# Attention in one step: all value matmuls in the first gap, all 128x128 matmuls in the second

## The chip, the core and the metric

The kernel runs on one core of a Trainium2 chip. TensorE (PE) multiplies, with its weight loads in rows of their own (PEld); VectorE (DVE), ScalarE (ACT) and GpSimd (POOL) work on its results; SyncE (SP) issues transfers. The engines run their own instruction streams in order and meet at semaphores. The metric is the device time of one execution in microseconds; lower is better.

## What is computed

Four layers, each a cross attention and a feed-forward stage, both behind a layer norm without weights and added to `x`. `x` and the context are 32 x 128 tokens of width 128 in fp32; the attention has 16 heads of 8. The feed-forward stages are mixtures of experts and are not touched.

```python
x = x + L0_xattn(layernorm(x), ctx, ctx, Wq, bq, Wk, bk, Wv, bv, Wo, bo)   # causal mask
x = x + L0_ffn(layernorm(x), ...)
x = x + L1_xattn(...)        # no mask
x = x + L1_ffn(...)
x = x + L2_xattn(...)        # the mask that is an input
x = x + L2_ffn(...)
x = x + L3_xattn(...)        # rotary positions, no mask
x = x + L3_ffn(...)
# an attention, per batch entry of 128 queries and 128 keys:
attn = softmax(where(mask, einsum('bhqd,bhkd->bhqk', q, k) * scale, NEG))
out = einsum('bhqk,bhkd->bhqd', attn, v).transpose(0, 2, 1, 3).reshape(B, S, HID) @ Wo.T + bo
```

## The kernel before

Each layer runs `project` (layer norm, queries, keys, values), `attend`, and a feed-forward stage. `attend` is called four times, in stages that the profile shows from 56.6, 419.3, 835.6 and 1156.1 us. It works on tiles t = 0 to 31, one batch entry each, in a software pipeline of 38 steps: every engine has one loop over i, and in a step works on different tiles.

A tile goes through these parts. *Scores*: four jobs (n = 0 to 3), each four heads in one PSUM bank of 128x512, by a matmul on 32 rows of the array (L370); the layers with masks add mask matmuls (L384, L386). DVE takes the row maximum of each job (`maximum`, L481), POOL splits the maxima into two bf16 parts (L571, L573), and PE transposes them (L444, a 128x128 matmul into `mt_turned`), which ACT copies to `mt` (L541). *Turned scores*: the same products with keys on the partitions, again four jobs (L379), from which a small bf16 matmul on 32 rows subtracts the maximum (L414, the corrections); ACT takes the exponential (`exponentials`, L523) into `pt`. *Values*: `values(t, f)` multiplies eight heads with the values, by matmuls on 32 columns of the array, four side by side (L423), for one half f of the heads, into `pv`. Each half is 16 instructions, since an fp32 matmul runs in two passes. ACT copies `pv` to `pvs` (`pv_copy`, L531), PE transposes it `back` (L451, two 128x128 matmuls), DVE divides by the sums (L492, L496) into `an`, PE transposes that into `at` (L465), ACT copies it (L552), PE multiplies with the output weights into `y` (L471, one 128x128 matmul in two passes), and DVE adds it to `x` (L506) and takes the statistics for the next norm (L510).

PE's `fill(s, st, half)` issues two score jobs of tile s and two turned jobs of tile st side by side, on the four groups of 32 rows. A step has two fills, and so two gaps between them:

```
fill 0 | values half 1 (t=i-3), transpose of the maxima (i-1), two transposes back (i-4)
fill 1 | values half 0 (t=i-3), transpose of the normalised tile (i-4), output product (i-5)
```

The score jobs take turns in three banks, the turned jobs in three others, so job n waits for the maximum or the exponential of job n - 3. Bank 6 holds `pv`, `at` and `mt_turned`; bank 7 holds `back` and `y`. The order on each engine is that of the code below; the waits are written out by hand.

Of the kernel before, what the change touches and what calls it, by code (L numbers as in the profile page):

```python
# [17 lines left out]
ALU = mybir.AluOpType  # L18
ACT = mybir.ActivationFunctionType
# [3 lines left out]
NT = 32  # L23
T = NT * P
GT = 4
# [299 lines left out]
def attend(nc, c, layer, own):  # L325
# [11 lines left out]
    pv = c.bank[6][:, 0:2 * P].rearrange("p (a q) -> p a q", a=2)  # L337
    at = c.bank[6][:, 2 * P:3 * P]
    mt_turned = c.bank[6][:, 3 * P:3 * P + P // 2].bitcast(BF16)
    back = c.bank[7][:, 0:2 * P]  # L340
    y = c.bank[7][:, 2 * P:3 * P]
# [4 lines left out]
    def live(t):  # L346
        return 0 <= t < NT
# [7 lines left out]
    with nc.Block() as block:  # L355
# [6 lines left out]
        def _(pe):  # L362
# [64 lines left out]
            for i in range(LAST):  # L427
                fill(i, i - 2, 0)

                if live(i - 3):  # L430
                    t = i - 3
                    pe.wait_ge(vx_ready, t + 1)
                    pe.wait_ge(exp_ready, 4 * t + 2)
                    if t >= 1:
                        pe.wait_ge(pv_ready, 2 * t)
                    if t >= 2:
                        pe.wait_ge(at_ready, t - 1)
                    values(t, 1)
                if live(i - 1):
                    t = i - 1  # L440
                    pe.wait_ge(parts_ready, t + 1)
                    if live(i - 5):
                        pe.wait_ge(at_ready, i - 4)
                    nc.tensor.transpose(mt_turned, c.parts[:, t % 2, :], c.identb[:]).then_inc(mt_psum, 1)  # L444
                if live(i - 4):
                    t = i - 4
                    pe.wait_ge(pv_ready, 2 * t + 2)
                    if t >= 2:
                        pe.wait_ge(x_ready, t - 1)
                    for f in range(2):  # L450
                        last = nc.tensor.transpose(back[:, f * P:(f + 1) * P], pvs[:, t % 2, f, :], c.ident[:])  # L451
                    last.then_inc(back_psum, 1)
                fill(i, i - 2, 1)

                if live(i - 1):
                    pe.wait_ge(mt_ready, i)
                if live(i - 3):
                    t = i - 3
                    pe.wait_ge(exp_ready, 4 * t + 4)
                    pe.wait_ge(pv_ready, 2 * t + 1)  # L460
                    values(t, 0)
                if live(i - 4):
                    t = i - 4
                    pe.wait_ge(n_ready, t + 1)
                    nc.tensor.transpose(at, an[:, t % 2, :], c.ident[:]).then_inc(at_psum, 1)  # L465
                if live(i - 5):
                    t = i - 5
                    pe.wait_ge(at_ready, t + 1)
                    if t >= 1:
                        pe.wait_ge(x_ready, t)  # L470
                    nc.tensor.matmul(y, at_sb[:, t % 2, :], wo, start=True, stop=True).then_inc(y_psum, 1)  # L471

        @block.vector
        def _(dve):

            def maximum(t, n):
                job, r = 4 * t + n, SCORE_ROWS[n]
                dve.wait_ge(scores, job + 1)
                if n == 0 and t >= 2:
                    dve.wait_ge(parts_ready, t - 1)  # L480
                nc.vector.reduce_max(m[:, t % 2, 4 * r:4 * r + 4],  # L481
                                     score_bank[job % 3].rearrange("p (h k) -> p h k", h=4), AX).then_inc(maxed, 1)

            heads = back.rearrange("p (h e) -> p h e", h=H)
            for i in range(LAST + 1):
                if live(i):
                    maximum(i, 0)
                    maximum(i, 1)
                if live(i - 4):
                    u = i - 4  # L490
                    dve.wait_ge(back_psum, u + 1)
                    nc.vector.reciprocal(rd[:, u % 2, :], heads[:, :, HD]).then_inc(rd_ready, 1)  # L492
                    dve.wait_ge(rd_ready, u + 1)
                    if u >= 2:
                        dve.wait_ge(at_psum, u - 1)
                    nc.vector.tensor_tensor(an[:, u % 2, :].rearrange("p (h d) -> p h d", h=H), heads[:, :, 0:HD],  # L496
                                            rd[:, u % 2, :].rearrange("p (h a) -> p h a", a=1).to_broadcast([P, H, HD]),
                                            ALU.mult).then_inc(n_ready, 1)
                if live(i):
                    maximum(i, 2)  # L500
                    maximum(i, 3)
                if live(i - 5):
                    t = i - 5
                    dve.wait_ge(y_psum, t + 1)
                    dve.wait_ge(bo_added, t // GT + 1)
                    nc.vector.tensor_tensor(c.x[:, t, :], c.x[:, t, :], y, ALU.add).then_inc(x_ready, 1)  # L506
                if live(i - 6):
                    t = i - 6
                    dve.wait_ge(x_ready, t + 1)
                    nc.vector.bn_stats(c.stats0[:, t, :], c.x[:, t, :]).then_inc(stats_ready, 1)  # L510

            dve.wait_ge(stats_ready, NT)
            moments(nc, c, dve, half_mean, links)

        @block.scalar
        def _(act):
# [6 lines left out]
                nc.scalar.activation(pt[:, t % 2, 4 * r:4 * r + 4, :].rearrange("p h q -> p (h q)"), turned_bank[job % 3],  # L523
                                     ACT.Exp, scale=scale).then_inc(exp_ready, 1)

            def pv_copy(t, f):
                n = 2 - f
                act.wait_ge(pv_psum, 2 * t + n)
                if t >= 2:
                    act.wait_ge(back_psum, t - 1)  # L530
                nc.scalar.activation(pvs[:, t % 2, f, :], pv[:, f, :], ACT.Identity).then_inc(pv_ready, 1)  # L531

            for i in range(LAST):
                if live(i - 2):
                    exponentials(i - 2, 0)
                if live(i - 1):
                    t = i - 1
                    act.wait_ge(mt_psum, t + 1)
                    if t >= 2:
                        act.wait_ge(st_psum, 4 * (t - 2) + 4)  # L540
                    nc.scalar.activation(mt[:, t % 2, :], mt_turned, ACT.Identity).then_inc(mt_ready, 1)  # L541
                if live(i - 3):
                    pv_copy(i - 3, 1)
                if live(i - 2):
                    exponentials(i - 2, 1)
                    exponentials(i - 2, 2)
                if live(i - 4):
                    t = i - 4
                    act.wait_ge(at_psum, t + 1)
                    if t >= 2:  # L550
                        act.wait_ge(y_psum, t - 1)
                    nc.scalar.activation(at_sb[:, t % 2, :], at, ACT.Identity).then_inc(at_ready, 1)  # L552
                if live(i - 3):
                    pv_copy(i - 3, 0)
                if live(i - 2):
                    exponentials(i - 2, 3)
            load_table(nc, c, ACT.Sqrt)
# [1460 lines left out]
```

## Time and profile before

| | |
|---|---|
| median of three runs | 1609.66 us (1603.33 to 1609.8) |
| the profiled execution | 1602.56 us, its span 1600.6 us |
| PE busy | 1272.1 us, 79% of the span |
| the four `attend` stages | 181.30, 163.20, 224.90 and 166.90 us |
| mean granted clock of TensorE | 0.860 |

All rows come from the one profiled execution. A line number is that of the code above; a busy row of PE says that a matmul was in flight, and in the timeline instructions that follow each other closely are merged (x and a count), with the start of the first and the time to the end of the last. Square brackets give the idle time ahead of an instruction and what ended it.

### The profile page before, as it was taken

The page shows a single profiled execution, that of the slowest core. Times are in us where ns is not written, and L with a number is a line of the kernel's source. Part 1 is how long each engine was busy: PE and PEld are TensorE (multiplying, and loading weights), DVE is VectorE, ACT ScalarE, POOL GpSimd, SP SyncE. Part 2 cuts the span into 40 slices and gives each one's busy share as a digit, 9 for nine tenths or more (in the row PEclk, how much of TensorE's full clock was granted, in tenths as well). Part 3 has the DMA queues.
Part 4 walks back from the last instruction along what each step waited for, and adds up shares of the span by engine and source line. Part 5 has one row for each costly group of instructions (what it writes and reads, how often), then busy time and mean ns, then how long its engine had stood idle before and what let it go on. Part 6 is the DMA issues. An engine that isn't in the chain of part 4 may idle for free. (4 is left out here: it accounts for less than half of the span.)

```text
span 1600.6 us, 38656 instructions
## 1 busy us (share of the span) xinstructions
PE 1272.1 (79%) x13623; PEld 793.1 (50%) x13624; DVE 924.9 (58%) x2265; ACT 639.6 (40%) x1604; POOL 552.9 (35%) x1109
## 2 busy tenths in 40 slices
PE   3999986998999972699379999966699996864640
PEld 2566655665555552477245555534355555433420
DVE  6566655556677754244564555548657766494324
ACT  1266652222366641355123444431046664442210
POOL 2144412001255412503322334201635422646860
PEclk9799995999899985799688999988879996985555
DMA  5000002800000030212100000010000002142329
GB/s 182 1 3 3 3 2 73 250 1 1 1 2 3 2 157 26 76 54 82 41 1 2 2 2 2 3 54 1 0 2 2 2 2 64 40 171 43 53 36 262
DMA packets 84301, 68.46 MB, mean 43 GB/s; under 512 B 10608, under 2 KB 80048, under 8 KB 82992
## 3 DMA queue, kind: packets, MB, share of 16 engines
q1 hardware_dynamic: 75952, 56.88, 11.5%
q0 software_dynamic: 8192, 9.45, 3.1%
q8 instruction: 103, 1.69, 0.4%
q14 instruction: 54, 0.44, 0.1%
HBM read 42.00 MB, written 24.30 MB: 41 GB/s over the span
## 5 line engine op out<-in xcount | busy, mean ns | idle before, releaser
L481 DVE TENSOR_REDUCE a_m<-psum 128x4 f32<-128x512 f32 x512 | 329.7, 686 | 252.4 <-PE psum L386 99.0
L523 ACT ACTIVATE a_pt<-psum 128x512 f32<-128x512 f32 x512 | 307.2, 601 | 243.0 <-PE psum L414 243.0
L370 PE MATMUL psum<-h_kbd,h_qT 32*128 32x512 f32 x1024 | 323.5, 682 | 23.7 <-PEq L184 21.6
L379 PE MATMUL psum<-h_qbd,h_kT 32*128 32x512 f32 x1024 | 309.8, 659 | 0.0
L423 PE MATMUL psum<-a_pt,v_x 128*32 128x128 f32 x4096 | 165.6, 280 | 2.5 <-ACT a_pvs L531 2.1
L571 POOL CAST max_parts<-a_m 128x16 bf16<-128x16 f32 x128 | 25.1, 196 | 397.5 <-DVE a_m L481 397.5
L414 PEld LDWEIGHTS psum<-a_mt,minus_sb 32*128 32x128 bf16 x2048 | 85.4, 94 | 86.9 <-issue 72.1
L370 PEld LDWEIGHTS psum<-h_kbd,h_qT 32*128 32x128 f32 x1024 | 90.4, 194 | 71.1 <-issue 43.8
L423 PEld LDWEIGHTS psum<-a_pt,v_x 128*32 128x32 f32 x4096 | 96.9, 109 | 30.0 <-issue 4.4
L414 PE MATMUL psum<-a_mt,minus_sb 32*128 32x128 bf16 x2048 | 109.5, 217 | 0.0
L379 PEld LDWEIGHTS psum<-h_qbd,h_kT 32*128 32x128 f32 x1024 | 86.6, 188 | 3.9 <-issue 2.4
L386 PE MATMUL psum<-mask_sb,ident_rows 32*128 32x512 bf16 x1024 | 81.6, 384 | 0.0
L312 PE MATMUL psum<-ident_sb,p_xn 128*128 128x128 f32 x128 | 21.6, 295 | 72.6 <-DVE p_xn L201 72.5
L1337 DVE TENSOR_TENSOR e_hb<-psum,w_b 128x512 f32<-128x512 f32 x48 | 33.2, 692 | 66.8 <-PE psum L1282 66.1
L531 ACT ACTIVATE a_pvs<-psum 128x128 f32<-128x128 f32 x256 | 69.7, 272 | 2.2 <-PE psum L423 2.1
L595 POOL TENSOR_SCALAR h_kbd<-h_kT,head_of 128x512 f32<-128x512 f32 x96 | 65.2, 692 | 0.0
L595 POOL TENSOR_SCALAR h_qbd<-h_qT,head_of 128x512 f32<-128x512 f32 x96 | 65.2, 692 | 0.0
L1231 POOL DMA_INDIRECT v_sb<-slots_y,w_slot x32 | 30.5, 953 | 94.1 <-DMA slots_y<-e_y 84.9
L541 ACT ACTIVATE a_mt<-psum 128x128 bf16<-128x128 bf16 x128 | 35.4, 277 | 68.1 <-PE psum L444 67.0
L312 PEld LDWEIGHTS psum<-ident_sb,p_xn 128*128 128x128 f32 x128 | 16.4, 150 | 89.5 <-DVE p_xn L201 52.9
L386 PEld LDWEIGHTS psum<-mask_sb,ident_rows 32*128 32x128 bf16 x1024 | 34.2, 94 | 52.0 <-issue 38.0
L584 POOL COPY v_x<-v_sb 128x64 f32<-128x64 f32 x256 | 52.0, 236 | 15.2 <-PE psum L423 15.2
(262 smaller groups left out, 2597.2 us busy)
## 6 DMA issues: line engine op xcount, KB each, us to landing
sum_rows<-zero_row SPq DMA_DIRECT2D x1, 8320.0 KB, 37.1
end_sums<-sum_rows SPq DMA_DIRECT2D x16, 512.0 KB, 7.3
w_w<-in_f_w SPq DMA_DIRECT2D x2, 2048.0 KB, 9.9
w_up<-in_f_up SPq DMA_DIRECT2D x1, 4096.0 KB
slots_x<-zero_row SPq DMA_DIRECT2D x2, 1536.0 KB, 9.9
e_xb<-slots_x SPq DMA_DIRECT2D x48, 64.0 KB, 1.8
slots_y<-e_y SPq DMA_DIRECT2D x48, 64.0 KB
x_sb<-in_x SPq DMA_DIRECT2D x4, 512.0 KB, 6.0
```

The costliest lines, as they stand in the source:

```text
L312: last = nc.tensor.transpose(xt_bank[g % 2][:, j * P:(j + 1) * P], xn[:, g % 2, j, :], c.ident[:])
L370: return nc.tensor.matmul(score_bank[job % 3], c.qT[r, tokens(t)], c.kbd[r, t // GT % 2, :, within(t)], start=True, stop=not masked)
L379: nc.tensor.matmul(turned_bank[job % 3], c.kT[r, tokens(t)], c.qbd[r, t // GT % 2, :, within(t)], start=True, stop=False)
L386: return nc.tensor.matmul(bank, c.ident_rows[r, s, :], c.mask[r, side, s].rearrange("p h k -> p (h k)"), start=False, stop=stop)
L414: last = nc.tensor.matmul(turned_bank[(4 * st + n) % 3][:, j * P:(j + 1) * P], c.minus[r, j, :], mt[r, st % 2, :], start=False, stop=j == 3)
L423: last = nc.tensor.matmul(pv[32 * g:32 * g + 32, f, :], c.vx[:, t % 2, h, :], pt[:, t % 2, h, :], start=odd == 0, stop=odd == 1)
L481: nc.vector.reduce_max(m[:, t % 2, 4 * r:4 * r + 4], score_bank[job % 3].rearrange("p (h k) -> p h k", h=4), AX).then_inc(maxed, 1)
L523: nc.scalar.activation(pt[:, t % 2, 4 * r:4 * r + 4, :].rearrange("p h q -> p (h q)"), turned_bank[job % 3], ACT.Exp, scale=scale).then_in ...
L531: nc.scalar.activation(pvs[:, t % 2, f, :], pv[:, f, :], ACT.Identity).then_inc(pv_ready, 1)
L541: nc.scalar.activation(mt[:, t % 2, :], mt_turned, ACT.Identity).then_inc(mt_ready, 1)
L584: last = nc.gpsimd.tensor_copy(dst[:, :, odd, 16 * odd:16 * odd + HD], src[:, :, odd, :])
L595: last = nc.gpsimd.tensor_scalar(wide[:, g % 2, j, :], of[:, g * GN:(g + 1) * GN], c.head_of[:, j:j + 1], 1.0, ALU.mult, ALU.mult)
```

## The change

In each step PE issues both halves of the values in the first gap, and all the 128x128 matmuls in the second: the transpose of the maxima (i-1), that of the normalised tile (i-4), the two transposes back (now of tile i-3, one step earlier) and the output product (i-5). ACT copies both halves of `pv` in one instruction of 128x256, between the second and the third exponential, and takes the copies `mt` and `at` behind the third. DVE adds `y` and takes the statistics between the two pairs of maxima (both of tile i-6), and normalises behind the last maximum (tile i-3). `pv_ready` now counts one per tile. The waits are rewritten so that PE writes no PSUM bank that ACT or DVE still reads: ahead of the values for the copies `mt` and `at`, ahead of the 128x128 block for the copy of `pv` and the normalisation. The number of matmuls is the same.

```diff
--- before.py
+++ after.py
@@ -431,43 +431,45 @@
                     t = i - 3
                     pe.wait_ge(vx_ready, t + 1)
                     pe.wait_ge(exp_ready, 4 * t + 2)
-                    if t >= 1:
-                        pe.wait_ge(pv_ready, 2 * t)
-                    if t >= 2:
+                    pe.wait_ge(mt_ready, min(i - 1, NT))
+                    if live(t - 2):
                         pe.wait_ge(at_ready, t - 1)
                     values(t, 1)
+                    pe.wait_ge(exp_ready, 4 * t + 4)
+                    values(t, 0)
+                fill(i, i - 2, 1)
+
                 if live(i - 1):
                     t = i - 1
                     pe.wait_ge(parts_ready, t + 1)
-                    if live(i - 5):
-                        pe.wait_ge(at_ready, i - 4)
+                    if live(i - 3):
+                        pe.wait_ge(pv_ready, i - 2)
                     nc.tensor.transpose(mt_turned, c.parts[:, t % 2, :], c.identb[:]).then_inc(mt_psum, 1)
                 if live(i - 4):
                     t = i - 4
-                    pe.wait_ge(pv_ready, 2 * t + 2)
-                    if t >= 2:
-                        pe.wait_ge(x_ready, t - 1)
+                    pe.wait_ge(n_ready, t + 1)
+                    if live(i - 3):
+                        pe.wait_ge(pv_ready, i - 2)
+                    if t >= 1:
+                        pe.wait_ge(at_ready, t)
+                    nc.tensor.transpose(at, an[:, t % 2, :], c.ident[:]).then_inc(at_psum, 1)
+                if live(i - 3):
+                    t = i - 3
+                    pe.wait_ge(pv_ready, t + 1)
+                    if t >= 1:
+                        pe.wait_ge(n_ready, t)
+                    if t >= 3:
+                        pe.wait_ge(x_ready, t - 2)
                     for f in range(2):
                         last = nc.tensor.transpose(back[:, f * P:(f + 1) * P], pvs[:, t % 2, f, :], c.ident[:])
                     last.then_inc(back_psum, 1)
-                fill(i, i - 2, 1)
-
-                if live(i - 1):
-                    pe.wait_ge(mt_ready, i)
-                if live(i - 3):
-                    t = i - 3
-                    pe.wait_ge(exp_ready, 4 * t + 4)
-                    pe.wait_ge(pv_ready, 2 * t + 1)
-                    values(t, 0)
-                if live(i - 4):
-                    t = i - 4
-                    pe.wait_ge(n_ready, t + 1)
-                    nc.tensor.transpose(at, an[:, t % 2, :], c.ident[:]).then_inc(at_psum, 1)
                 if live(i - 5):
                     t = i - 5
                     pe.wait_ge(at_ready, t + 1)
                     if t >= 1:
                         pe.wait_ge(x_ready, t)
+                    if live(i - 4):
+                        pe.wait_ge(n_ready, t + 2)
                     nc.tensor.matmul(y, at_sb[:, t % 2, :], wo, start=True, stop=True).then_inc(y_psum, 1)
 
         @block.vector
@@ -486,9 +488,21 @@
                 if live(i):
                     maximum(i, 0)
                     maximum(i, 1)
-                if live(i - 4):
-                    u = i - 4
+                if live(i - 6):
+                    t = i - 6
+                    dve.wait_ge(y_psum, t + 1)
+                    dve.wait_ge(bo_added, t // GT + 1)
+                    nc.vector.tensor_tensor(c.x[:, t, :], c.x[:, t, :], y, ALU.add).then_inc(x_ready, 1)
+                    dve.wait_ge(x_ready, t + 1)
+                    nc.vector.bn_stats(c.stats0[:, t, :], c.x[:, t, :]).then_inc(stats_ready, 1)
+                if live(i):
+                    maximum(i, 2)
+                    maximum(i, 3)
+                if live(i - 3):
+                    u = i - 3
                     dve.wait_ge(back_psum, u + 1)
+                    if live(i - 5):
+                        dve.wait_ge(y_psum, i - 4)
                     nc.vector.reciprocal(rd[:, u % 2, :], heads[:, :, HD]).then_inc(rd_ready, 1)
                     dve.wait_ge(rd_ready, u + 1)
                     if u >= 2:
@@ -496,18 +510,6 @@
                     nc.vector.tensor_tensor(an[:, u % 2, :].rearrange("p (h d) -> p h d", h=H), heads[:, :, 0:HD],
                                             rd[:, u % 2, :].rearrange("p (h a) -> p h a", a=1).to_broadcast([P, H, HD]),
                                             ALU.mult).then_inc(n_ready, 1)
-                if live(i):
-                    maximum(i, 2)
-                    maximum(i, 3)
-                if live(i - 5):
-                    t = i - 5
-                    dve.wait_ge(y_psum, t + 1)
-                    dve.wait_ge(bo_added, t // GT + 1)
-                    nc.vector.tensor_tensor(c.x[:, t, :], c.x[:, t, :], y, ALU.add).then_inc(x_ready, 1)
-                if live(i - 6):
-                    t = i - 6
-                    dve.wait_ge(x_ready, t + 1)
-                    nc.vector.bn_stats(c.stats0[:, t, :], c.x[:, t, :]).then_inc(stats_ready, 1)
 
             dve.wait_ge(stats_ready, NT)
             moments(nc, c, dve, half_mean, links)
@@ -523,35 +525,32 @@
                 nc.scalar.activation(pt[:, t % 2, 4 * r:4 * r + 4, :].rearrange("p h q -> p (h q)"), turned_bank[job % 3],
                                      ACT.Exp, scale=scale).then_inc(exp_ready, 1)
 
-            def pv_copy(t, f):
-                n = 2 - f
-                act.wait_ge(pv_psum, 2 * t + n)
-                if t >= 2:
-                    act.wait_ge(back_psum, t - 1)
-                nc.scalar.activation(pvs[:, t % 2, f, :], pv[:, f, :], ACT.Identity).then_inc(pv_ready, 1)
-
             for i in range(LAST):
                 if live(i - 2):
                     exponentials(i - 2, 0)
+                    exponentials(i - 2, 1)
+                if live(i - 3):
+                    t = i - 3
+                    act.wait_ge(pv_psum, 2 * t + 2)
+                    if t >= 2:
+                        act.wait_ge(back_psum, t - 1)
+                    nc.scalar.activation(pvs[:, t % 2], pv, ACT.Identity).then_inc(pv_ready, 1)
+                if live(i - 2):
+                    exponentials(i - 2, 2)
                 if live(i - 1):
                     t = i - 1
                     act.wait_ge(mt_psum, t + 1)
+                    if live(i - 4):
+                        act.wait_ge(at_psum, i - 3)
                     if t >= 2:
                         act.wait_ge(st_psum, 4 * (t - 2) + 4)
                     nc.scalar.activation(mt[:, t % 2, :], mt_turned, ACT.Identity).then_inc(mt_ready, 1)
-                if live(i - 3):
-                    pv_copy(i - 3, 1)
-                if live(i - 2):
-                    exponentials(i - 2, 1)
-                    exponentials(i - 2, 2)
                 if live(i - 4):
                     t = i - 4
                     act.wait_ge(at_psum, t + 1)
                     if t >= 2:
                         act.wait_ge(y_psum, t - 1)
                     nc.scalar.activation(at_sb[:, t % 2, :], at, ACT.Identity).then_inc(at_ready, 1)
-                if live(i - 3):
-                    pv_copy(i - 3, 0)
                 if live(i - 2):
                     exponentials(i - 2, 3)
             load_table(nc, c, ACT.Sqrt)
```

## Rows read from the trace of the kernel before

**Rows 1.** The page: busy time of TensorE; its granted clock in 40 slices.
```profile
PE 1272.1 (79%) x13623; PEld 793.1 (50%) x13624; DVE 924.9 (58%) x2265; ACT 639.6 (40%) x1604; POOL 552.9 (35%) x1109
...
PEclk9799995999899985799688999988879996985555
```

**Rows 2.** Stretches, the attention stages: length, busy PE, PEld, DVE, ACT, POOL, clock, DMA.
```profile
56.60:237.90 181.30, 178.30 (x3264) 108.00 (x3264) 113.37 (x256) 99.76 (x258) 66.61 (x184) 0.95 0.01 3
419.30:582.50 163.20, 159.35 (x2240) 90.34 (x2240) 113.37 (x256) 99.75 (x258) 66.62 (x184) 0.96 0.01 2
835.60:1060.50 224.90, 221.20 (x3264) 121.78 (x3264) 113.39 (x256) 99.76 (x258) 66.66 (x184) 0.96 0.01 2
1156.10:1323.00 166.90, 163.06 (x2240) 91.41 (x2240) 113.25 (x256) 99.75 (x258) 66.63 (x184) 0.93 0.01 2
```

**Rows 3.** The same view, the middle of the second stage.
```profile
440.00:560.00 120.00, 120.00 (x1825) 67.84 (x1828) 91.56 (x207) 79.98 (x210) 60.05 (x159) 1.00 0.01 3
```

**Rows 4.** Timeline of PE, one step of the second stage: start, length, instruction.
```profile
499.92 0.69 PE L370 MATMUL psum<-h_kbd,h_qT 32*128 32x512 f32 x1
...
501.22 0.65 PE L423 MATMUL psum<-a_pt,v_x 128*32 128x128 f32 x16
501.79 0.33 PE L465 MATMUL psum<-ident_sb,a_an 128*128 128x128 f32 x1
...
502.27 0.69 PE L370 MATMUL psum<-h_kbd,h_qT 32*128 32x512 f32 x1
...
502.81 0.59 PE L370 MATMUL psum<-h_kbd,h_qT 32*128 32x512 f32 x1
...
503.24 0.40 PE L414 MATMUL psum<-a_mt,minus_sb 32*128 32x128 bf16 x8
503.57 0.64 PE L423 MATMUL psum<-a_pt,v_x 128*32 128x128 f32 x16
504.14 0.23 PE L444 MATMUL psum<-ident_bf,max_parts 128*128 128x128 bf16 x1
...
504.53 0.69 PE L370 MATMUL psum<-h_kbd,h_qT 32*128 32x512 f32 x1
```

**Rows 5.** Timeline of PE, narrow windows: the last 8 and 4 values, the last corrections.
```profile
501.46 0.40 PE L423 MATMUL psum<-a_pt,v_x 128*32 128x128 f32 x8
...
501.57 0.29 PE L423 MATMUL psum<-a_pt,v_x 128*32 128x128 f32 x4
...
503.41 0.23 PE L414 MATMUL psum<-a_mt,minus_sb 32*128 32x128 bf16 x2
```

**Rows 6.** Timeline of PE, one gap of the third stage.
```profile
920.49 0.33 PE L465 MATMUL psum<-ident_sb,a_an 128*128 128x128 f32 x1
...
920.97 0.69 PE L370 MATMUL psum<-h_kbd,h_qT 32*128 32x512 f32 x1
```

**Rows 7.** Groups by line and form: a copy of 128x256 on ACT (another stage).
```profile
L674 ACT ACTIVATE s_hT<-psum 128x256 f32<-128x256 f32 x32 | 12.5, 391 | 0.8 <-PE psum L700 0.7
```

**Rows 8.** Timelines of DVE and ACT, the step of rows 4.
```profile
503.43 1.29 DVE L481 TENSOR_REDUCE a_m<-psum 128x4 f32<-128x512 f32 x2 [0.56 <-PE psum L370]
...
503.66 0.60 ACT L523 ACTIVATE a_pt<-psum 128x512 f32<-128x512 f32 x1 [0.57 <-PE psum L414]
```

**Rows 9.** Timeline of all engines, the end of the second stage.
```profile
574.85 0.64 PE L423 MATMUL psum<-a_pt,v_x 128*32 128x128 f32 x16
...
579.96 0.29 DVE L496 TENSOR_TENSOR a_an<-psum,a_rd 128x128 f32<-128x128 f32 x1
580.30 0.14 PEld L465 LDWEIGHTS psum<-ident_sb,a_an 128*128 128x128 f32 x1 [0.91 <-DVE a_an L496]
```

**Rows 10.** One line's instructions: a second wait on PE's queue; min/median/max ns.
```profile
L435 PEldq EVENT_SEMAPHORE  x124: 51/51/51, 80.4 to 1316.8; - x124
```

**Rows 11.** Timeline, the head of the second stage.
```profile
424.60 0.10 PEld L444 LDWEIGHTS psum<-ident_bf,max_parts 128*128 128x128 bf16 x1 [1.72 <-POOL max_parts L573]
```

**Rows 12.** Stretches, the start of the second stage, columns as in rows 2.
```profile
420.50:434.20 13.70, 12.86 (x51) 7.55 (x53) 7.58 (x12) 2.54 (x6) 1.58 (x9) 0.50 0.00 0
```

## The prediction

> **What bounds the kernel now.** I read four views, from the coarse to the fine. The page first: TensorE is busy for 79% of the span, more than any other engine, and its clock is at or near full speed over most of the span [rows 1]. The change touches `attend` alone, so the second view is the table of stretches over the four attention stages: 181.3 + 163.2 + 224.9 + 166.9 = 736.3 us, in which TensorE stands still for only 3 to 4 us each [rows 2]. Third, a stretch from the middle of the second stage: 120.00 us of matmul in 120.00 us at a clock of 1.00, VectorE at 91.56, ScalarE at 79.98 [rows 3]. TensorE sets the pace there and nothing else does. But a busy matmul row says only that some matmul was in flight, so the fourth view is the timeline of TensorE in one step [rows 4]. There the reader is to look at starts, not at durations: the fill that starts at 499.92 comes again at 504.53, a step of 4.61 us, made of two halves, 2.35 us (to 502.27) and 2.26 us.
>
> **What in a step is work and what is changing over.** Value matmuls follow each other in groups of four, 0.11 us apart (starts at 501.46 and 501.57) [rows 5]. From the last group to the first 128x128 matmul at 501.79 it takes 0.22 us, twice that. From the last pair of correction matmuls (503.41) to the first value matmul (503.57) it takes 0.16 us [rows 4, 5]. In a fill the second pass starts 0.54 us after the first, but the corrections only 0.43 us after the second [rows 4]: some 0.1 us of the first weight load lies bare. So each time the shape of the tile changes (32 rows high, 32 columns wide, full), about 0.1 us goes by, and 0.1 us more before a fill. A step of before has six such changes: fill, values, full, fill, values, full. The step of after has four: fill, values, fill, full.
>
> **The new step from these rows.** Fill to values is 1.30 us (499.92 to 501.22, and 502.27 to 503.57). One half's values, with the change to the next shape, are 0.57 us; the other half adds four groups of 0.11, so both take 1.01. The second fill is 1.30. The full-size block costs 0.39 for the maximum's transpose and the two of the values (504.14 to 504.53, the change to the next fill within), and three more passes at 0.11 (one transpose of the normalised tile, the output product in two passes): 0.72. Sum 1.30 + 1.01 + 1.30 + 0.72 = 4.33 against 4.61: 0.28 us a step. Masks make the fill longer in two stages but not the rest: in the third stage the full-size matmuls with the change to the next fill take the same 0.48 us (920.49 to 920.97 against 501.79 to 502.27) [rows 4, 6]. Steps 4 to 33 have all parts, so 30 steps in four stages: 120 x 0.28 = 33.6 us.
>
> One change of shape is in no row: values straight to a fill. From below, 0.16 us, the shortest change with its own slot; from above 0.32, the values' own 0.22 plus the bare 0.1 if my 1.30 for the fill should not hold it all. I take 0.22, since the drain belongs to the values before it. The bounds move the sum by -7 and +12 us.
>
> The Trainium skill, "TensorEngine Tiling (Array Packing)", section "Key Properties", says that any change of tiling mode drains the engine. By it all changes weigh the same; my rows give about 0.9 us for the six of a step, a third of it is 0.30 us, and the sum would be 36 us in place of 33.6. The trace agrees in kind: no change in rows 4 and 5 is free.
>
> **What the new order must not make late.** Every moved instruction keeps its count; the two value copies become one of 128x256, of which a like one takes 0.39 us [rows 7], on an engine that idles a third of the time [rows 3]. I cost ScalarE at nothing, covered by TensorE, except at one place. An exponential starts 1.39 us after its fill (502.27 to 503.66) and takes 0.60 [rows 4, 8]; a release by a plain wait takes 0.05 us (580.25 to 580.30) [rows 9]. So the second turned product of the next step's first fill, which needs the bank of the third exponential, can go 2.04 us after the second fill began. In the new order it wants to go after 1.30 + 0.72 = 2.02 us, plus the few instructions ahead of it. That is level: no stall, and no room. Before, it had 2.35 us [rows 4]. This is what is late next: whatever shortens the full-size block further is given to this wait.
>
> VectorE: the two maxima start 1.16 us after their fill and take 1.29 [rows 4, 8]; the first frees its bank after about 1.85, with the release 1.90, ahead of 2.02. The normalisation, now behind the last maximum, starts 2.45 us after the second fill, 0.43 into the next step. The four small VectorE operations of a step take 91.56/120 x 4.61 - 2 x 1.29 = 0.94 us together, so half of that, and the next maximum is due at 1.16. It fits with some 0.2 us to spare; VectorE goes from 76% to 81%. POOL's parts follow the last maximum as before and are asked for one gap later than before, so they cost nothing.
>
> Waits added: `mt_ready` ahead of the values, `pv_ready`, `n_ready`, `at_ready` ahead of each part of the full-size block. Behind a waiting instruction stands all of TensorE, and then everyone. Their producers (the copies at the end of the step before, the normalisation at 0.9 to 1.0) are done 0.3 us to 2.5 us ahead by the times above. A second wait on one instruction costs 51 ns of TensorE's queue [rows 10]; before has such ones in every step too, and TensorE shows no gap for them [rows 3], so they run ahead. I take zero; with all eleven waits of the full-size block in the open it would be 0.56 us a step.
>
> **Ends of a stage.** In the tail the pipeline empties and latencies count: from 574.85 [rows 9] to the stage's end at 582.50 [rows 2], 7.65 us. With the new order, counted from the end of the last fill and worked out as an estimate from the exponential's 0.60, the copy's 0.39, the pass of 0.11 and the plain wait: the fourth exponential ends at 1.4, the values at 2.1, their copy at 2.5, transposes 2.75 to 3.3, output product of the tile before to 3.5, normalisation 4.05, transpose, copy and product to 5.5, addition and statistics 6.2. That is 1.5 us less, because two tiles' chains no longer take turns: 6 us in four stages, 0 to 8. At the head of this stage the first transpose's weight load waited 1.72 us for POOL [rows 11]; it now stands behind a second fill. Most of that wait lay under a matmul still in flight, so I count 1 us in all.
>
> **Sum.** 33.6 + 6 + 1 = 40.6 us. The profiled execution took 1602.56 us, its span 1600.6 and 2 us around it; 1602.6 - 40.6 = 1562.0. The three runs have a median of 1609.66 (from 1603.33), so runs lie up to 0.4% over the profiled one; I put the forecast at 1564, near the profile's side.
>
> **The rivals.**
> - *Part of it is eaten by the third exponential.* If that release takes 0.2 us instead of 0.05, each step loses 0.15, 18 us in all: 1582. For it: the level count above. Against it: the plain waits of the tail at 0.05.
> - *Nothing comes of it* (1595 to 1610): VectorE's or ScalarE's order makes TensorE wait 0.28 us a step somewhere. Against it: shares of 81% and under.
> - *Slower: the waits in the full-size block lie bare.* Four transposes and one product now carry eleven waits within 0.72 us. At 51 ns each [rows 10] they are 0.56 us, less 0.28 gained: 0.28 x 120 = 34 us lost, less the 7 us of the ends: 1630. It decides from six waits in the open on, where the gain of a step is gone. Against it: the 120.00 of 120.00 us.
> - *The clock.* Each stage runs its first steps at 0.50, in the second stage for 13.7 us [rows 12]. If gathering the transposes cost another such stretch per stage, half of it is lost: 4 x 7 = 27 us, 1591. The clock of 1.00 through a step that holds the same transposes speaks against it [rows 3]. The Trainium skill, "TensorE: Matmul & The Clock Gate", section "Part 4: PE-mode transpose", says that transposes do not count as activity in the same way; by it the clock could fall in this block, and the rows so far do not bear that out.
> - *More*, under 1550: the new change of shape at its lower bound and the first, half-speed steps gaining double.
>
> **How the numbers follow.** Forecast 0.64 (its own range 1555 to 1582: the bounds -7 and +12, the tail between 8 and 0), partly eaten 0.18, nothing 0.08, clock 0.03, waits bare 0.05, more 0.02. A change within 0.5% (8 us) can't be told from none here. Faster takes the forecast, the eaten and the more, and part of the clock: 0.85; same 0.09; slower 0.06. The range runs from 1551 to 1592: it holds the forecast, the eaten one and most of the clock's.
>
> **What would show it.** In the timeline of a middle step of the second stage: a period near 4.33 us, value matmuls x32 in one row of about 0.9 us, then a fill after 0.2 us, then one block of four transposes and the output product in about 0.72. The stages should take some 172, 153, 215 and 157 us. Wrong if TensorE waits for ScalarE's exponential ahead of the second turned product (then the period is longer by that gap), if gaps stand inside the full-size block (waits bare), if DVE's normalisation comes after 1.16 of the next step, or if the granted clock is under 1.00 in mid-stage. The prediction fails as a whole if the period stays at 4.5 or more.

## The result: 1565.55 us, and the profile after

| | before | after |
|---|---|---|
| median | 1609.73 us (4 runs, 1603.33 to 1615.39) | 1565.55 us (4 runs, 1563.71 to 1570.90) |
| ratio | | 0.9732, 95% interval 0.9688 to 0.9776 |
| profiled execution | 1602.56 us, span 1600.6 | 1563.71 us, span 1561.7 |

The change takes 2.7%: 44.2 us between the medians and 38.85 between the profiled executions, against a sum of 40.6. The median lies 1.6 us over the forecast of 1564, in the range and in the narrower one. The page of after answers to [rows 1]. From here on a line number is that of the kernel after, or of the experiment's own kernel; the names of tiles are the same in all of them.

```profile
PE 1235.4 (79%) x13615; PEld 805.7 (52%) x13624; DVE 924.1 (59%) x2265; ACT 615.8 (39%) x1476; POOL 553.1 (35%) x1109
...
PEclk9899995999799975799787999978889997985555
```

TensorE keeps its share of 79%: the span and its busy time shrink together, by 38.9 and 36.7 us. That is what it looks like when the pace-setter gets quicker and nobody else takes its place. ScalarE has 128 instructions fewer, one copy per tile. The stretches, columns as in [rows 2]: the four attention stages, then the middle of the second.

```profile
56.60:227.60 171.00, 168.23 (x3264) 110.75 (x3264) 113.11 (x257) 93.75 (x226) 66.68 (x184) 0.96 0.01 3
408.90:564.90 156.00, 152.46 (x2240) 94.20 (x2240) 112.98 (x257) 93.77 (x226) 66.61 (x184) 0.94 0.01 2
818.00:1035.50 217.50, 213.84 (x3264) 127.31 (x3264) 113.12 (x257) 93.72 (x226) 66.65 (x184) 0.95 0.01 2
1131.10:1285.20 154.10, 150.50 (x2240) 92.77 (x2240) 113.07 (x257) 93.72 (x226) 66.61 (x184) 0.95 0.01 2
430.00:550.00 120.00, 120.00 (x1951) 75.30 (x1945) 96.47 (x219) 79.45 (x193) 61.92 (x166) 1.00 0.01 3
```

Beside [rows 2] the stages lose 10.3, 7.2, 7.4 and 12.8 us, 37.7 in all: practically the whole difference is here. VectorE goes from 76% [rows 3] to 80%; TensorE still has 120.00 us of matmul in 120.00. One step, the timeline of PE beside [rows 4]:

```profile
489.65 0.69 PE L370 MATMUL psum<-h_kbd,h_qT 32*128 32x512 f32 x1
...
490.62 0.40 PE L414 MATMUL psum<-a_mt,minus_sb 32*128 32x128 bf16 x8
490.95 1.08 PE L423 MATMUL psum<-a_pt,v_x 128*32 128x128 f32 x32
491.96 0.69 PE L370 MATMUL psum<-h_kbd,h_qT 32*128 32x512 f32 x1
...
492.93 0.40 PE L414 MATMUL psum<-a_mt,minus_sb 32*128 32x128 bf16 x8
493.25 0.23 PE L447 MATMUL psum<-ident_bf,max_parts 128*128 128x128 bf16 x1
493.32 0.28 PE L455 MATMUL psum<-ident_sb,a_an 128*128 128x128 f32 x1
493.44 0.38 PE L464 MATMUL psum<-ident_sb,a_pvs 128*128 128x128 f32 x2
493.65 0.39 PE L473 MATMUL psum<-w_attn,a_at 128*128 128x128 f32 x2
493.97 0.69 PE L370 MATMUL psum<-h_kbd,h_qT 32*128 32x512 f32 x1
...
494.00 0.69 PE L379 MATMUL psum<-h_qbd,h_kT 32*128 32x512 f32 x1
```

The starts give 1.30 (fill to values), 1.01 (values to fill), 1.29 (fill to block) and 0.72 (block to fill): 4.32 us, each term as predicted. No instruction was made quicker; two changes of shape are gone. The engines that have to keep up, in the timelines of ACT and DVE beside [rows 8]:

```profile
492.09 0.38 ACT L537 ACTIVATE a_pvs<-psum 128x256 f32<-128x256 f32 x1
493.35 0.60 ACT L525 ACTIVATE a_pt<-psum 128x512 f32<-128x512 f32 x1 [0.87 <-PE psum L414]
```

```profile
490.81 1.29 DVE L483 TENSOR_REDUCE a_m<-psum 128x4 f32<-128x512 f32 x2 [0.24 <-PE psum L370]
...
494.60 0.29 DVE L510 TENSOR_TENSOR a_an<-psum,a_rd 128x128 f32<-128x128 f32 x1
```

The third exponential starts at 493.35, 1.39 us after its fill, and ends at 493.95; with the plain wait of 0.05 [rows 9] its bank is free at 494.00. There the second turned product (L379) starts, the last of the four that open the fill at 493.97. The two meet within 0.01 us: no stall, no room. VectorE's normalisation ends at 494.89, 0.92 into the step, and the maximum that follows the normalisation waits for TensorE (0.24 us at 490.81, one step earlier), not TensorE for it.

### The profile page after: what moved, and what is told of

The parts are those of the page before. It is cut to its first block and busy times, and to the rows that moved or that the text cites. A ratio compares the mean times of both kernels' runs of the same rounds, so it can differ in the third digit from the quotient of the medians.

```text
span 1561.7 us, 38528 instructions
## 1 busy us (share of the span) xinstructions
PE 1235.4 (79%) x13615; PEld 805.7 (52%) x13624; DVE 924.1 (59%) x2265; ACT 615.8 (39%) x1476; POOL 553.1 (35%) x1109
## 5 line engine op out<-in xcount | busy, mean ns | idle before, releaser
L525 ACT ACTIVATE a_pt<-psum 128x512 f32<-128x512 f32 x512 | 294.4, 601 | 267.5 <-PE psum L414 267.5
L370 PE MATMUL psum<-h_kbd,h_qT 32*128 32x512 f32 x1024 | 322.3, 679 | 23.9 <-PEq L184 21.6
L379 PE MATMUL psum<-h_qbd,h_kT 32*128 32x512 f32 x1024 | 306.8, 654 | 0.0
L423 PE MATMUL psum<-a_pt,v_x 128*32 128x128 f32 x4096 | 138.8, 276 | 1.0 <-ACT a_at L553 1.0
L423 PEld LDWEIGHTS psum<-a_pt,v_x 128*32 128x32 f32 x4096 | 104.4, 110 | 14.7 <-issue 1.8
L379 PEld LDWEIGHTS psum<-h_qbd,h_kT 32*128 32x128 f32 x1024 | 86.5, 187 | 2.8 <-issue 1.6
L605 POOL TENSOR_TENSOR x_sb<-x_sb,b_rows 128x512 f32<-128x512 f32 x32 | 40.6, 1269 | 46.5 <-SPq L355 46.5
L1745 DVE TENSOR_SCALAR x_ys<-psum,x_rows 64x128 f32<-64x128 f32 x64 | 22.4, 350 | 56.8 <-DMA sum_rows<-x_ys,w_sumidx 42.1
## 6 DMA issues: line engine op xcount, KB each, us to landing
sum_rows<-zero_row SPq DMA_DIRECT2D x1, 8320.0 KB, 36.7
```

What stands on the lines that cost most here:

```text
L370: return nc.tensor.matmul(score_bank[job % 3], c.qT[r, tokens(t)], c.kbd[r, t // GT % 2, :, within(t)], start=True, stop=not masked)
L379: nc.tensor.matmul(turned_bank[job % 3], c.kT[r, tokens(t)], c.qbd[r, t // GT % 2, :, within(t)], start=True, stop=False)
L423: last = nc.tensor.matmul(pv[32 * g:32 * g + 32, f, :], c.vx[:, t % 2, h, :], pt[:, t % 2, h, :], start=odd == 0, stop=odd == 1)
L605: nc.gpsimd.tensor_tensor(c.x[:, part, :], c.x[:, part, :], c.brow[:, 2 * layer + 1:2 * layer + 2, :].to_broadcast([P, GT, P]), ALU.add).t ...
```

## The experiments

The step in the middle of the second stage (the mean of 20 steps, from one start of a maximum to the next) tells orders apart to 0.01 us, where medians scatter by some microseconds. It is 4.607 us before and 4.323 after. All experiments start from the kernel after; their ratios, with 95% intervals, are against the kernel before.

**What a change of shape costs.** Theory A: the gain is two changes of shape. Rival B: only the matmul work counts, the shapes do not matter, and the gain came from the copies and the queues. The same spare transpose is put once where it adds a change (between the corrections and the values), and once where it adds none (at the head of the block).

```diff
+    spare = c.bank[6][:, 3 * P + P // 2:4 * P].bitcast(BF16)
...
+                    nc.tensor.transpose(spare, c.identb[:], c.identb[:])   # first kernel
                     values(t, 1)
...
+                    nc.tensor.transpose(spare, c.identb[:], c.identb[:])   # second kernel
                     nc.tensor.transpose(mt_turned, ...
```

> The changed kernel with one more matmul in each step, a bf16 transpose of the identity into spare PSUM, 128x128, ahead of the values; nothing uses its result. It stands alone between a fill and the values, so a step has five changes of tile shape in place of four. Theory A (each change of shape costs about 0.1 us beyond the work): the step grows by its slot of 0.056 and one drain of 0.1, 0.16 us in all, 4.32 to 4.48, and the kernel by 124 x 0.16 = 20 us, to 1584. Theory B (only matmul work counts, the gain of the change came from the copies and the queues): 4.38, plus 7 us, 1572.

> The control for the run before: the same additional bf16 transpose in each step, but inside the block of 128x128 matmuls of the second gap, so the step keeps four changes of shape. Theory A: 0.056 us a step, 4.38, plus 7 us, 1572. Theory B: the same, 1572. The two runs differ by one change of shape and by nothing else: theory A wants 13 us between them, theory B none.

Measured: ahead of the values 1590.54 us (ratio 0.9888, 0.985 to 0.9925), the step 4.485; in the block 1570.98 us (0.9769, 0.9733 to 0.9805), the step 4.373. The timeline of PE in the first kernel:

```profile
502.45 0.40 PE L415 MATMUL psum<-a_mt,minus_sb 32*128 32x128 bf16 x8
502.79 0.23 PE L438 MATMUL psum<-ident_bf 128*128 128x128 bf16 x1
502.95 1.08 PE L424 MATMUL psum<-a_pt,v_x 128*32 128x128 f32 x32
```

and in the second:

```profile
500.86 0.40 PE L415 MATMUL psum<-a_mt,minus_sb 32*128 32x128 bf16 x8
501.18 0.23 PE L448 MATMUL psum<-ident_bf 128*128 128x128 bf16 x1
501.25 0.22 PE L449 MATMUL psum<-ident_bf,max_parts 128*128 128x128 bf16 x1
```

The transpose alone puts 0.050 us on the step; the same one between two other shapes, 0.162. The difference, 0.112 us, is one change of shape, the "about 0.1" of the prediction. Both steps fit A; B's 4.38 for the first kernel falls. The profiled executions differ by 18.7 us where A wanted 13: 120 steps of 0.112 are 13.4, and at the start of the second stage the first kernel has a granted clock of 0.50 for 20.5 us, the second for 10.2; half of that difference is 5.1 (an estimate). The Trainium skill, "TensorEngine Tiling (Array Packing)", section "Key Properties", says that a change of tiling mode drains the engine; these two runs agree in that a change is not free: 0.112 us for one.

**One change put back.** The transpose of the maxima goes back behind the values: five changes in a step.

```diff
                     values(t, 0)
+                if live(i - 1):
+                    t = i - 1
+                    pe.wait_ge(parts_ready, t + 1)
+                    nc.tensor.transpose(mt_turned, ...)   # and no longer in the block
                 fill(i, i - 2, 1)
...
                     act.wait_ge(pv_psum, 2 * t + 2)
+                    if live(i - 1):
+                        act.wait_ge(mt_psum, i)
```

> The changed kernel with the transpose of the maxima put back into the first gap, behind the values; the copy of the values waits for it. Five changes of shape. Theory A with the exponential's release as second bound (the next step's first fill may not start its second turned product sooner than 2.04 us after the second fill began): values to transpose 1.01, transpose to fill 0.16, so 2.47 from fill to fill, and then 2.04 as the block is now only 0.65: 4.51, plus 22 us, 1587. Theory A without that bound: 2.47 and 1.95 to 2.0, 4.42 to 4.47, plus 12 to 18 us. Theory B: 4.32, no change.

(The transpose also loses its wait for the copy of `pv`.) Measured 1588.34 us (0.9891, 0.9851 to 0.993), the step 4.484, 0.161 over after. That is A again and not B, but it lies between the two forms of A. The timelines tell more: behind the shorter block the fill starts at 501.75 and its fourth product at 501.79, which is 0.05 after the third exponential's end (501.14 + 0.60), so the release is touched but costs 0.02 us at most. The block is 0.70 us and not the expected 0.65, as the slot behind its first transpose, now the one in fp32, is 0.17 (501.05 to 501.22) where after has 0.12.

**And the block shortened further.** The transpose of the normalised tile goes there as well; still five changes, but the second gap is now only the two transposes back and the output product. ScalarE's copy of `pv` waits for this transpose too, which itself no longer waits for that copy.

```diff
                     nc.tensor.transpose(mt_turned, ...)
+                if live(i - 4):
+                    t = i - 4
+                    pe.wait_ge(n_ready, t + 1)
+                    if t >= 1:
+                        pe.wait_ge(at_ready, t)
+                    nc.tensor.transpose(at, ...)   # and no longer in the block
                 fill(i, i - 2, 1)
```

> As the run before, and the transpose of the normalised tile stands in the first gap too, right behind that of the maxima. Still five changes of shape; 0.11 us of work moves from the second gap to the first. Theory A with the exponential's release as second bound: fill to fill 2.58, then still 2.04: 4.62, plus 35 us, 1600, all of the gain lost although a change of shape fewer than before is left. Theory A without that bound: as the run before, 4.42 to 4.47, 12 to 18 us, since the same work only stands elsewhere. Theory B: 4.32.

Measured 1606.80 us (0.9993, 0.9971 to 1.0015), the step 4.600. The whole gain is lost, with one change of shape fewer than before. The timeline of PE, the fill behind the short block:

```profile
501.07 0.44 PE L460 MATMUL psum<-ident_sb,a_pvs 128*128 128x128 f32 x2
501.34 0.39 PE L469 MATMUL psum<-w_attn,a_at 128*128 128x128 f32 x2
501.66 0.69 PE L370 MATMUL psum<-h_kbd,h_qT 32*128 32x512 f32 x1
501.66 0.69 PE L379 MATMUL psum<-h_qbd,h_kT 32*128 32x512 f32 x1
501.67 0.69 PE L370 MATMUL psum<-h_kbd,h_qT 32*128 32x512 f32 x1
501.81 0.69 PE L379 MATMUL psum<-h_qbd,h_kT 32*128 32x512 f32 x1
```

and of ACT:

```profile
501.16 0.60 ACT L521 ACTIVATE a_pt<-psum 128x512 f32<-128x512 f32 x1 [0.76 <-PE psum L414]
```

Three of the four products go at 501.66; the fourth goes at 501.81, 0.05 after the exponential ends (501.16 + 0.60). Of the 0.277 us that this step has over after, up to 0.14 is that wait and 0.11 the change of shape; the small rest is not assigned. The release is a real second bound.

**The release without a changed order.** The output product in bf16 saves a pass in the block, with the order untouched.

```diff
-... an=([P, 2, P], F32), at=([P, 2, P], F32),
+... an=([P, 2, P], F32), at=([P, 2, P], BF16), wob=([P, P], BF16),   # wob: a copy of wo, made once a stage
...
-nc.tensor.matmul(y, at_sb[:, t % 2, :], wo, start=True, stop=True)...
+nc.tensor.matmul(y, at_sb[:, t % 2, :], wob[:], start=True, stop=True)...
```

> The changed kernel with the output product of the attention in bf16: the copy of the transposed attention and the output weights are rounded, so the result differs from the reference by bf16's rounding there. Its 128x128 product takes one pass of 0.056 us in place of two of 0.11, and the block of the second gap becomes 0.165 us shorter, at the same four changes of shape. Theory A with the exponential's release as second bound: nothing is gained, the fourth matmul of the next fill waits some 0.17 us more for the third exponential and the step stays at 4.32 to 4.35, the kernel at 1562 to 1567. Theory A with TensorE as the only bound: 4.16, 20 us less, 1546.

Measured 1564.83 us (0.9716, 0.9666 to 0.9765), the step 4.323, unchanged to the thousandth. The timelines of PE and of ACT:

```profile
501.67 0.22 PE L474 MATMUL psum<-a_wob,a_at 128*128 128x128 bf16 x1
501.82 0.69 PE L370 MATMUL psum<-h_kbd,h_qT 32*128 32x512 f32 x1
...
502.01 0.69 PE L379 MATMUL psum<-h_qbd,h_kT 32*128 32x512 f32 x1
```

```profile
501.36 0.60 ACT L526 ACTIVATE a_pt<-psum 128x512 f32<-128x512 f32 x1 [0.86 <-PE psum L414]
```

The block is 0.17 us shorter (the fill starts 0.15 after the product where it was 0.32), and the fourth product gives all of it back: it goes at 502.01, 0.19 after the fill's first and 0.05 after the exponential's end at 501.96. This is the sentence "whatever shortens the full-size block further is given to this wait", seen.

**The other gap.** With `pt` and the values in bf16, the first gap loses half its passes.

```diff
-pt=([P, 2, H, P], F32), ...
+pt=([P, 2, H, P], BF16), ...
...
-c.vx = sb("v_x", [P, 2, H, 32])
+c.vx = sb("v_x", [P, 2, H, 32], BF16)
```

> The changed kernel with the exponentials and the values rounded to bf16, so that the 16 value matmuls of a step take one pass each: 4 groups of 0.056 us in place of 8 of 0.11; the result differs from the reference by that rounding. The first gap shrinks from 1.01 to about 0.35 us. With the exponential's release as second bound: from the first to the second fill 2.04 us (the fourth matmul of the second fill waits for the first exponential), and 2.02 back, so 4.06 a step, 31 us less, 1534; both fills then wait for ScalarE. With TensorE as the only bound: 1.66 + 2.02 = 3.68, 77 us less, 1488.

Measured 1528.32 us (0.9497, 0.9447 to 0.9548), the step 4.031. In the timeline of PE the first gap shrinks from 1.01 to 0.34 us:

```profile
481.06 0.41 PE L423 MATMUL psum<-a_pt,v_x 128*32 128x128 bf16 x16
481.40 0.69 PE L370 MATMUL psum<-h_kbd,h_qT 32*128 32x512 f32 x1
...
481.81 0.69 PE L379 MATMUL psum<-h_qbd,h_kT 32*128 32x512 f32 x1
```

and of ACT:

```profile
481.16 1.09 ACT L525 ACTIVATE a_pt<-psum 128x512 bf16<-128x512 f32 x2 [0.61 <-PE psum L414]
```

The gap loses 0.67 us, the step only 0.29: the fill's fourth product goes 0.41 after the first, where after has 0.02 at 491.98. It goes 0.05 after the end of the first of these two exponentials (481.16 + 0.60); so 4.03 and not 3.68. Either gap, once short, meets the release of an exponential about 2 us after its fill began. In the kernel after, the first gap (2.31 us between fills) is TensorE's own, the second (2.01) touches that bound.

**The waits.** Satisfied waits are added ahead of the transpose of the normalised tile, the two transposes back and the product: two each, and in another kernel six each. Not every wait is an event of its own in the trace: the events in TensorE's queue ahead of these three parts go from three in a step to six, and to twelve.

```diff
+                    for k in range(2):   # second kernel: range(6)
+                        pe.wait_ge((vx_ready, parts_ready)[k % 2], max(t - 1, 1))
                     nc.tensor.transpose(at, ...
```

> The changed kernel with two more waits ahead of each of three parts of the 128x128 block (the transpose of the normalised tile, the transposes back, the output product), on semaphores that were satisfied long before. If TensorE's queue runs ahead, as the four second waits of the block in the changed kernel's trace do by 0.5 us and more, the step stays at 4.32 us. If waits of the block lie in the open, three to six of 51 ns or more are added, 0.15 to 0.4 us a step, 18 to 45 us in all.

> The same with six more waits ahead of each of the three parts. In the changed kernel's trace the block's second waits run 0.125 us apart, and the last is done 0.59 us before the output product's weight load. Nine more of them are 1.1 us, so the queue's lead is used up: the output product comes some 0.5 us late and the step grows to about 4.85, 60 us in all. If waits cost TensorE nothing whatever their number, 4.32.

Measured in one run each: 1568.09 us with a step of 4.323, and 1596.30 us with a step of about 4.75 (4.69 to 4.85). One line's events in after and in the kernel with six waits, the form of [rows 10]:

```profile
L454 PEldq EVENT_SEMAPHORE  x124: 51/51/1103, 86.8 to 1281.7; - x124
```

```profile
L456 PEldq EVENT_SEMAPHORE  x512: 51/51/778, 82.6 to 1312.0; - x171
```

and the block of that kernel, in the timeline of PE:

```profile
503.03 0.23 PE L447 MATMUL psum<-ident_bf,max_parts 128*128 128x128 bf16 x1
503.10 0.28 PE L457 MATMUL psum<-ident_sb,a_an 128*128 128x128 f32 x1
503.34 0.41 PE L468 MATMUL psum<-ident_sb,a_pvs 128*128 128x128 f32 x2
503.78 0.46 PE L479 MATMUL psum<-w_attn,a_at 128*128 128x128 f32 x2
504.17 0.69 PE L370 MATMUL psum<-h_kbd,h_qT 32*128 32x512 f32 x1
```

Three more events are free, as the queue runs ahead of the array. Nine more use the lead up: the transpose behind the first four still starts on time (0.07 after the one before, as in after), then the starts drift apart, 0.24, 0.44 and 0.39 us where after has 0.12, 0.21 and 0.32. Between 503.34 and 503.78 lie four events; so one in the open costs about 0.1 us, twice its row of 51 ns (an estimate from these starts). Mask matmuls make the fill longer in the first and the third stage: in the third the same kernel keeps after's step of 6.050, in the first it has 4.96 where after has 4.77.

**One copy or two.** The copy of `pv` as two of 128x128.

```diff
-nc.scalar.activation(pvs[:, t % 2], pv, ACT.Identity).then_inc(pv_ready, 1)
+nc.scalar.activation(pvs[:, t % 2, 0, :], pv[:, 0, :], ACT.Identity)
+nc.scalar.activation(pvs[:, t % 2, 1, :], pv[:, 1, :], ACT.Identity).then_inc(pv_ready, 1)
```

> The changed kernel with the copy of the values split again into two of 128x128 on ScalarE, one behind the other, both behind both halves of the values. If ScalarE's one copy less was part of the gain (theory B), the step grows from 4.32 us by up to the 0.16 us that a second copy takes there. By theory A the copies lie between the second and the third exponential, where ScalarE stands idle for 0.87 us, and the step stays at 4.32.

Measured in one run: 1571.24 us, the step 4.323. The one copy less has no share in the gain; ScalarE had the time either way. That run lies just above the highest of after's own (1570.90), with the step alike, so its total tells nothing more.

## Why the prediction was right, point by point

- **The step.** Predicted 4.61 to 4.33, measured 4.607 to 4.323. In the first and third stages, with masks, the gain is the same 0.283. The change of shape in no row, values to a fill, took the middle value: 1.01 us for both halves with it. At 0.112 us each, two changes are 0.22 of the 0.284; by the same price the six of a step are 0.67, not the "about 0.9" from which the prediction had 36 us. The other 0.06 stands in the rows. The timeline of PE before, in the step of [rows 4]:

```profile
501.96 0.39 PE L471 MATMUL psum<-w_attn,a_at 128*128 128x128 f32 x2
```

The slot behind the first matmul of a full-size block is 0.17 us where that one is in fp32 (501.79 to 501.96, and so in the kernel with the one change put back), against 0.12 and less further on in a block. Before had such a block in each step; after's only block begins with the bf16 transpose, whose slot is 0.07. Why the first one in fp32 takes longer is not shown. The bare weight load ahead of a fill is no part of the gain, since a fill takes 1.30 and 1.29 us in both orders.
- **The count of steps: too high.** The prediction takes 30 steps a stage, 33.6 us. The scores end in step 31 and the output product begins in step 5, so all parts stand together in 27 steps only; steps 4 and 5 gain about 0.1 us each in the mean of the four stages, and the last gap lies in the tail. From the maximum of tile 4 to the last corrections the stages lose 7.9, 7.7, 7.9 and 7.6 us, 31.1 in all.
- **The third exponential.** Predicted "level", and the rows of after show it level within 0.01 us. The rival that part is eaten there had the right place and no price, since the release took 0.05 and not 0.2. The bf16 product and the shortened block show that it is the next bound.
- **VectorE and ScalarE.** The normalisation ends at 0.92 of the next step (predicted 0.98), the next maximum is due at 1.16, VectorE is at 80% (81%). The two-copy kernel confirms the one copy less at nothing.
- **The waits.** Zero was right. The rival's threshold, six waits in the open, was too high: at about 0.1 us each and not 51 ns, three would take the gain (an estimate). But they have to be in the open first, which took between three and nine more events than the change adds.
- **The clock.** No further stretch at half speed came in mid-stage: the granted clock is 1.00 there with the block in it. The Trainium skill, "TensorE: Matmul & The Clock Gate", section "Part 4: PE-mode transpose", says that transposes do not count as activity in the same way; gathered into one block of 0.72 us in every 4.32 they did not bring the clock down here.
- **The ends: the mis-sized term.** Predicted 1.5 us per stage, 6 in all; measured from the end of the last corrections to the end of the last statistics 7.59 before and 6.35 to 6.66 after, 4.1 in all. The timeline of all engines at the end of the second stage, beside [rows 9]:

```profile
562.46 0.46 PE L473 MATMUL psum<-w_attn,a_at 128*128 128x128 f32 x2
562.58 0.28 ACT L553 ACTIVATE a_at<-psum 128x128 f32<-128x128 f32 x1 [1.26 <-PE psum L455]
...
562.95 0.29 DVE L495 TENSOR_TENSOR x_sb<-x_sb,psum 128x128 f32<-128x128 f32 x1 [0.27 <-PE psum L473]
...
563.39 0.77 PE L473 MATMUL psum<-w_attn,a_at 128*128 128x128 f32 x2 [0.47 <-DVE x_sb L495]
...
564.51 0.29 DVE L497 BATCH_NORM_STATS2 stats<-x_sb 128x6 f32<-128x128 f32 x1
```

The working let the last product follow its copy. That copy ends at 562.86, but `y` is one PSUM tile: the product waits until the addition of the tile before has read it (563.24) and starts at 563.39. It also takes 0.77 us and not 0.46 as the one before it, at a granted clock of 0.50, the lower of its two levels (563.39 to 564.16). In the first stage, where the clock is 1.00 to the end, the tail is 6.35; before, it is 1.00 in all four tails. Up to the normalisation every estimated moment holds to 0.2 us.

- **The heads: a term lost in the clock.** Predicted 1 us. From the first fill to the maximum of tile 4 the stages lose 1.2, -1.3, -1.4 and 4.5 us, in sum 3.1. It goes with the length of the half-speed stretch at the stage's start: 17.1, 13.7, 17.1 and 22.1 us before, the second of them in [rows 12]; after, in the same view:

```profile
58.00:71.70 13.70, 13.70 (x75) 6.88 (x73) 6.09 (x10) 0.79 (x3) 1.18 (x6) 0.50 0.00 1
409.60:426.70 17.10, 16.40 (x90) 8.79 (x88) 8.94 (x14) 3.67 (x8) 2.60 (x11) 0.50 0.00 0
819.20:839.70 20.50, 19.61 (x87) 9.01 (x86) 6.44 (x10) 1.36 (x3) 1.27 (x7) 0.50 0.00 1
1131.20:1143.40 12.20, 11.45 (x39) 5.52 (x42) 6.35 (x10) 1.36 (x3) 2.44 (x7) 0.50 0.01 1
```

Shorter by 3.4, longer by 3.4 twice, shorter by 9.9: the signs of the four numbers, and half of each (1.7, -1.7, -1.7, 5.0; an estimate, by the prediction's own "half of it is lost") leaves at most 0.5 us of them. So the stages' own forecasts (172, 153, 215, 157) missed by up to 3 us, while their sum of 697 stands against 698.6. Over the eleven kernels' profiles these stretches run from 10.2 to 23.9 us in the first three stages with no relation to the order. In the fourth they are 22.1 in the two kernels with a step of 4.60 or 4.61 and 12.1 to 15.9 in the nine others; whether the order has a part in that is open. A gain of 1 us at the heads can't be read from such runs.
- **The sum: right in part by luck.** With the stages counted from the first fill to the last statistics, 31.1 + 4.1 + 3.1 = 38.3 us stand against 33.6 + 6 + 1 = 40.6. Steps and tails were taken 2.5 and 1.9 too high, and the clock at the heads gave 2.1 back. And the 1.6 us between the median and the forecast are less than the 7 us over which after's own runs spread.

## What to carry to other kernels

Where TensorE is never idle, look at the starts around each change of tile shape, price one change, and count how many a loop body has: gathering work by shape saved 0.28 us of 4.61 here with the same matmuls. Before shortening a phase, find the release that it will meet next, as time from what started it; here that told to 0.02 us where the gain ends. In a drain, follow every single-buffered PSUM tile, as it strings out what the pipeline had overlapped.

## What the runs showed that was not expected

- The step repeats to 0.001 us between kernels that leave the bounds alone (4.323 in after, with three more events, with two copies, and with the product in bf16), while whole runs of one kernel spread over 7 us. A step read from one profile decides what medians can't.
- An event in TensorE's queue, 51 ns in its row, costs about 0.1 us once the queue's lead is gone, and nothing before.
- The half-speed stretch at the start of one and the same stage differs by up to 10 us between kernels (10.2 to 20.5 in the second).
- The slot behind a full-size fp32 matmul is 0.17 us where it is the first of its shape and 0.11 to 0.12 where it is not.
